# The first matrix of a graph perceptron applied before the neighbour sum, and GpSimd in the stage before it

## The chip, the cores and the metric

The kernel runs on one core of a Trainium2 chip. The metric is the device time of one execution in microseconds (us). A core has five engines with instruction streams of their own: TensorE (PE, matrix products into PSUM; PEld are its weight loads), VectorE (DVE), ScalarE (ACT), GpSimd (POOL) and SyncE (SP, which here only issues DMAs). They meet only where one waits for a semaphore of another.

## The reference

Four graph layers follow each other over the same 6250 nodes of 256 features and 106,250 edges, each followed by x = layernorm(x + layer(x)): an attention layer, a perceptron over neighbour sums, a layer of two attentions, and a sum with relation weights. The change concerns the end of the first layer and the second:

```python
agg = jax.ops.segment_sum(h[src], dst, num_segments=h.shape[0])
z = (1.0 + eps) * h + agg
z = jax.nn.relu(z @ W1 + b1) @ W2 + b2
r = z + h
ln = (r - mu) * jax.lax.rsqrt(var + LN_EPS) * gamma + beta
return jax.nn.relu(ln)
```

A sum over neighbours and a product with W1 may be exchanged: z @ W1 equals (1 + eps)(h @ W1) plus the sum of the rows of h @ W1 over the neighbours.

## The kernel before

Nodes lie in 49 blocks of 128 (BLOCKS), seven blocks to a group (GROUP), seven groups (GROUPS). `g.X` keeps all node features in SBUF, `g.sums` the sums of a pass over the edges. `graph_layers` runs one stage after the other with a barrier of all engines between them. Four stages matter.

- The attention pass `aggregate_attention` (twice more in the program), which leaves `g.sums` with weighted sums and denominators.
- The gap stage, `finish_first` with the helper class `Attended` (tiles named sb_f): SP loads each group's own rows from the table in HBM (`load`, L1250); a product with the node's own head weights (`scale_on_scalar`, L1290, 28 instructions of 64 columns) goes to T; DVE adds the sums (L1301), multiplies by the reciprocal denominators (L1302), adds to `g.X` (L1352) and takes the statistics of the layer norm (`Norm.spread`, L546 to L551); ACT takes the root (L556), DVE makes the factors (`factors`, L561, L562), ACT normalises (`apply`, L570). SP stores each normalised group as `node_rows` (L1329), behind which the next load of own rows is queued.
- The second pass, `aggregate` (tag a1): POOL gathers 831 tiles of 128 rows of `node_rows` by edge (L1163), up to HOLD = 57 of them ahead; PE multiplies each by a one-hot matrix (L1188) that DVE makes (L1198), and DVE adds the result to `g.sums` (L1216), which it has cleared (L1220).
- The perceptron. DVE makes z (`make_z`, L1755). PE turns a block (L1633), ACT copies it (L1687), PE multiplies with W1 (L1644), ACT applies bias and ReLU (L1695), PE multiplies with W2 (L1655), ACT copies the result out (L1704); DVE adds h + b2 (L1774), then comes the first norm `ln1`, gamma, beta, ReLU and the addition to `g.X` (L1785 to L1787), the second norm `ln2`, and the `Projection` of the next attention (L632, L641, L653, L666, L669), stored in `gat_rows`. PE and ACT take `layers` of a group and then the projection of the group two behind. PSUM slots are two per kind (SL = 2).

In all of them the order on each engine is that of the written program, with no scheduler. The helpers `Norm` and `Projection` serve other stages too and stay as they are. In the gap stage SP's loop reads:

```python
for c, (a, z) in enumerate(cuts):
    if c + 2 < GROUPS:
        at.load(sp, c + 2)
    sp.wait_ge(ln.applied, c + 1)
```

## Time and profile before

| | us |
|---|---|
| median of 3 runs | 6866.55 |
| lowest and highest | 6865.47, 6869.27 |
| the profiled execution | 6870.9 |
| its span in the profile | 6869.1 |
| gap stage, first SP issue to next stage's first gather | 1276.11 to 1395.56 |
| second pass, from there to the perceptron's first issue | 1395.56 to 2443.62 |
| perceptron, to the next stage's first gather | 2443.62 to 2717.06 |

Times in the trace count from the start of the span. The three stages are 1441 us of it; the rest is the layout stage, three attention passes and the last layer, which the change leaves alone. A busy time is no bound by itself: within a stage, the wait that ends last is what counts, and the timeline shows it. Names such as ps_mlp_pt or sb_f_t are PSUM and SBUF tiles of the kernel.

### The profile page before, as it was taken

What the parts mean: (1) busy time and instruction counts of PE and PEld (TensorE: products, weight loads), DVE (VectorE), ACT (ScalarE), POOL (GpSimd) and SP (SyncE); (2) the same over time, 40 slices, a digit from 0 to 9 for tenths busy, and PEclk for the clock granted to TensorE, in tenths of its full rate; (3) what the DMA queues carried; (4) which work ended last, traced back from release to release, by engine and by line L of the source; (5) the groups of instructions that cost most, each with busy time, mean ns of one, the idle gap of its engine ahead of it and who ended that gap; (6) DMA issues with size and microseconds to landing.
All of it is one profiled execution on the core that took longest, in us unless ns stands there. A gap on an engine that the chain in (4) does not pass through costs nothing. (4 is left out here: it accounts for less than half of the span.)

```text
span 6869.1 us, 97168 instructions
## 1 busy us (share of the span) xinstructions
PE 4703.5 (68%) x17079; PEld 3304.1 (48%) x17079; DVE 4329.2 (63%) x14950; ACT 3220.5 (47%) x12358; POOL 4107.2 (60%) x4331
## 2 busy tenths in 40 slices
PE   5777777345556565777777667777779998655554
PEld 4444444133333354444444444444458886333332
DVE  4788888755555554787778777787761101555555
ACT  3777777600000034788888577777753332000001
POOL 2777777167777711777777277777720002777775
PEclk8777777677787787777777777777789999777877
DMA  5555555333333311444444444454444444333333
GB/s 162 161 162 162 164 163 162 101 108 106 106 106 106 106 40 53 138 138 138 137 139 139 132 135 138 138 140 138 137 140 164 159 152 134 106 106 106 106 106 115
DMA packets 432045, 884.38 MB, mean 129 GB/s; under 512 B 81889, under 2 KB 262957, under 8 KB 431437
## 3 DMA queue, kind: packets, MB, share of 16 engines
q0 software_dynamic: 207024, 581.79, 30.7%
q1 hardware_dynamic: 217505, 289.36, 13.0%
q10 hardware_dynamic: 6924, 6.92, 0.3%
q8 instruction: 178, 2.92, 0.2%
q14 instruction: 414, 3.39, 0.2%
HBM read 710.50 MB, written 168.96 MB: 128 GB/s over the span
## 5 line engine op out<-in xcount | busy, mean ns | idle before, releaser
L810 POOL DMA_INDIRECT sb_a_rows<-gat_rows,sb_src_rows x2637 | 2516.7, 954 | 1281.4 <-issue 1272.9
L911 ACT ACTIVATE sb_a_rows<-sb_a_rows,sb_a_ex 128x65 f32<-128x65 f32 x10548 | 2546.9, 335 | 5.7
L881 PE MATMUL ps_a_psum<-sb_a_rows,sb_a_onehot 128*128 128x268 f32 x5274 | 2004.0, 527 | 411.2 <-DVE sb_a_onehot L923 247.0
L1188 PE MATMUL ps_a_psum<-sb_a_rows,sb_a_onehot 128*128 x3516 | 1215.8, 502 | 1001.4 <-ACTq L1173 509.9
L881 PEld LDWEIGHTS ps_a_psum<-sb_a_rows,sb_a_onehot 128*128 128x128 f32 x5274 | 1224.5, 254 | 944.9 <-DVE sb_a_onehot L923 671.3
L1188 PEld LDWEIGHTS ps_a_psum<-sb_a_rows,sb_a_onehot 128*128 128x128 f32 x3516 | 816.9, 247 | 1399.7 <-issue 1267.8
L1163 POOL DMA_INDIRECT sb_a_rows<-relation_rows,sb_tile_rows x831 | 787.0, 947 | 997.0 <-SPq L1148 744.1
L942 DVE TENSOR_TENSOR sb_sums<-sb_sums,ps_a_psum 128x268 f32 x2460 | 1054.2, 429 | 37.2 <-PE ps_a_psum L881 20.4
L1163 POOL DMA_INDIRECT sb_a_rows<-node_rows,sb_tile_rows x831 | 786.6, 947 | 407.4 <-issue 226.9
L923 DVE TENSOR_SCALAR sb_a_onehot<-sb_iota_f,sb_place 128x128 f32<-128x128 f32 x2637 | 804.9, 306 | 37.3 <-issue 34.1
L1478 PE MATMUL ps_rel_py<-sb_rel_w,sb_rel_xt 128*128 128x256 f32 x3136 | 687.2, 380 | 1.8 <-ACT sb_rel_out L1493 1.8
L854 PE MATMUL ps_a_pnode<-sb_scores,sb_a_turned 128*128 x2655 | 350.1, 193 | 434.3 <-issue 377.5
L1478 PEld LDWEIGHTS ps_rel_py<-sb_rel_w,sb_rel_xt 128*128 128x128 f32 x3136 | 593.6, 191 | 81.3 <-ACT sb_rel_out L1493 2.2
L1202 DVE TENSOR_SCALAR sb_a_onehot<-sb_iota_f,sb_place,sb_edge_w 128x128 f32<-128x128 f32 x879 | 324.1, 369 | 426.4 <-POOLq L1153 198.9
L854 PEld LDWEIGHTS ps_a_pnode<-sb_scores,sb_a_turned 128*128 128x128 bf16 x2655 | 266.4, 101 | 591.4 <-issue 524.2
L1216 DVE TENSOR_TENSOR sb_sums<-sb_sums,ps_a_psum 128x256 f32 x879 | 370.6, 422 | 236.9 <-PE ps_a_psum L1188 224.8
L1687 ACT ACTIVATE sb_mlp_zt<-ps_mlp_pt 128x256 f32<-128x256 f32 x49 | 17.9, 380 | 1065.9 <-PE ps_mlp_pt L1633 1065.9
L1216 DVE TENSOR_TENSOR sb_x<-sb_x,ps_a_psum 128x256 f32 x879 | 370.6, 422 | 227.4 <-PE ps_a_psum L1188 217.1
L556 ACT ACTIVATE sb_end_std<-sb_end_std 128x7 f32<-128x7 f32 x7 | 1.4, 197 | 1060.8 <-DVE sb_end_std L551 1060.8
L1493 ACT ACTIVATE sb_rel_out<-ps_rel_py 128x512 f32<-128x512 f32 x392 | 233.8, 597 | 434.6 <-PE ps_rel_py L1478 434.6
L906 ACT ACTIVATE sb_a_ex<-sb_a_alpha 128x124 f32<-128x124 f32 x177 | 54.3, 307 | 794.2 <-DVE sb_a_alpha L1052 794.2
L1198 DVE TENSOR_SCALAR sb_a_onehot<-sb_iota_f,sb_place 128x128 f32<-128x128 f32 x879 | 268.9, 306 | 235.9 <-issue 176.7
(208 smaller groups left out, 3424.5 us busy)
## 6 DMA issues: line engine op xcount, KB each, us to landing
relation_rows<-sb_rel_out SPq DMA_DIRECT2D x98, 1024.0 KB, 4.4
sb_a_turned<-edge_to_node SPq DMA_DIRECT2D x118, 480.0 KB
sb_a_rows<-gat_rows,sb_src_rows POOLq DMA_INDIRECT x2637
sb_a_places<-places_in_block SPq DMA_DIRECT2D x59, 480.0 KB
edge_to_node<-sb_a_turned SPq DMA_DIRECT2D x59, 480.0 KB
gat_rows<-sb_p_rows SPq DMA_DIRECT2D x21, 938.0 KB, 4.3
sb_f_own_rows<-gat_rows SPq DMA_DIRECT2D x20, 938.0 KB
sb_a_rows<-node_rows,sb_tile_rows POOLq DMA_INDIRECT x831
```

Of the source, the lines that this page charges most:

```text
L810: pool.indirect_dma_start(out=G[:, q % SLOTS, k, :], out_offset=None, in_=g.table, in_offset=bass.IndirectOffsetOnAxis(ap=g.rows[:, q * K ...
L854: last = nc.tensor.matmul(p_node[:, k * 6 * HEADS:(k + 1) * 6 * HEADS], turned01[:, k * P:(k + 1) * P], g.scores[:, bass.ds(blk[k], 1), :, ...
L881: nc.tensor.matmul(p_sum[:, k % OHS, 0:ROW], onehot[:, k % OHS, :], G[:, b, k, :], start=True, stop=True).then_inc(summed, 1)
L911: last = act.activation(part, part, ACT.Copy, scale=ex[:, b, k * HEADS + h:k * HEADS + h + 1])
L923: dve.tensor_scalar(onehot[:, k % OHS, :], g.iota_f[:, :], g.place[:, bass.ds(s, 1)], None, ALU.is_equal)\
L942: dve.tensor_tensor(acc, acc, p_sum[:, k % OHS, 0:ROW], ALU.add)\
L1163: pool.indirect_dma_start(out=G[:, t % HOLD, :], out_offset=None, in_=table, in_offset=bass.IndirectOffsetOnAxis(ap=rows[:, t:t + 1], axis ...
L1188: nc.tensor.matmul(p_sum[:, k % OHS, 0:DIM], onehot[:, k % OHS, :], flat(G[:, bass.ds(slot[k], 1), :]), start=True, stop=True).then_inc(su ...
L1198: dve.tensor_scalar(onehot[:, k % OHS, :], g.iota_f[:, :], g.place[:, bass.ds(s, 1)], None, ALU.is_equal)\
L1202: dve.tensor_scalar(onehot[:, k % OHS, :], g.iota_f[:, :], g.place[:, bass.ds(s, 1)], weights[:, bass.ds(s, 1)], ALU.is_equal, ALU.mult).t ...
L1216: dve.tensor_tensor(acc, acc, p_sum[:, k % OHS, 0:DIM], ALU.add)\
L1478: last = self.nc.tensor.matmul(self.p_y[:, n % self.BANKS, r * DIM:(r + 1) * DIM], self.xT[:, j % 2, f * P:(f + 1) * P], self.w3[:, f, n * ...
```

## The change

The product with W1 moves from the perceptron into the gap stage. `finish_first` normalises a group, PE turns it (p_t, four slots) and multiplies with W1 (p_y, four slots), and DVE copies the result into `g.sums`, from where SP stores it as `node_rows`; all loads of own rows are issued ahead of the stores. The product of own rows with head weights moves from ACT to POOL, one instruction per group. The second pass gathers rows of h @ W1, and `g.sums`, which already holds each node's own row, is multiplied by 1 + eps and given b1 by DVE in place of being cleared. The perceptron begins with the ReLU, which ACT takes with its copy of the turned block, keeps h + b2 in R, adds each block's product to it on DVE, and runs in ten ticks of one group: layer of group t, first norm of group t-1, second norm of t-2, projection of t-3, mixed block by block on PE and ACT. The projection has turning slots of its own in PSUM.

Line numbers below are those of each version. On VectorE in the gap stage, one group before (the factors are those of the group behind it):

```order
L1301 TENSOR_TENSOR sb_f_t<-sb_f_t,sb_sums 128x1792
L1302 TENSOR_TENSOR sb_f_t<-sb_f_t,sb_f_den 128x1792
L1352 TENSOR_TENSOR sb_x<-sb_x,sb_f_t 128x1792
L561 RECIPROCAL sb_f_inv<-sb_f_std 128x7
L562 SCALAR_TENSOR_TENSOR sb_f_shift<-sb_f_mv,sb_f_inv 128x7
L546 BN_STATS sb_f_stats<-sb_x 128x6 x7
L549 BN_AGGR sb_f_mv<-sb_f_stats 128x2 x7
L551 TENSOR_SCALAR sb_f_std<-sb_f_mv 128x7
```

And one of the later groups now, on the same engine:

```order
L1325 TENSOR_TENSOR sb_f_t<-sb_f_t,sb_sums 128x1792
L1326 TENSOR_TENSOR sb_f_t<-sb_f_t,sb_f_den 128x1792
L1429 TENSOR_TENSOR sb_x<-sb_x,sb_f_t 128x1792
L546 BN_STATS sb_f_stats<-sb_x 128x6 x7
L549 BN_AGGR sb_f_mv<-sb_f_stats 128x2 x7
L551 TENSOR_SCALAR sb_f_std<-sb_f_mv 128x7
L561 RECIPROCAL sb_f_inv<-sb_f_std 128x7
L562 SCALAR_TENSOR_TENSOR sb_f_shift<-sb_f_mv,sb_f_inv 128x7
L1422 COPY sb_sums<-ps_f_py 128x256 x7
```

The factors stand directly behind the statistics, and seven copies out of PSUM, of the group two behind, stand ahead of the next group's additions.

On VectorE in a middle tick of the perceptron now, from the additions out of PSUM to those ahead of gamma (ps_mlp_pz is the product with W2):

```order
L1774 TENSOR_TENSOR sb_mlp_r<-sb_mlp_r,ps_mlp_pz 128x256
L546 BN_STATS sb_mlp_n_stats<-sb_mlp_r 128x6 x7
L549 BN_AGGR sb_mlp_n_mv<-sb_mlp_n_stats 128x2 x7
L551 TENSOR_SCALAR sb_mlp_n_std<-sb_mlp_n_mv 128x7
L1774 TENSOR_TENSOR sb_mlp_r<-sb_mlp_r,ps_mlp_pz 128x256 x2
L561 RECIPROCAL sb_mlp_n_inv<-sb_mlp_n_std 128x7
L562 SCALAR_TENSOR_TENSOR sb_mlp_n_shift<-sb_mlp_n_mv,sb_mlp_n_inv 128x7
L1774 TENSOR_TENSOR sb_mlp_r<-sb_mlp_r,ps_mlp_pz 128x256
L546 BN_STATS sb_mlp_n_stats<-sb_x 128x6 x7
L549 BN_AGGR sb_mlp_n_mv<-sb_mlp_n_stats 128x2 x7
L551 TENSOR_SCALAR sb_mlp_n_std<-sb_mlp_n_mv 128x7
L1774 TENSOR_TENSOR sb_mlp_r<-sb_mlp_r,ps_mlp_pz 128x256 x2
```

Both statistics of a tick stand between the seven additions (one, two, one, two and one more behind gamma), where before one operation on a whole group added the bias (L1774) and both statistics stood free.

The diff at its core:

```diff
+            @block.sync
+            def _(sp):
+                if b1 is not None:
+                    sp.dma_start(bias[:, :], b1.partition_broadcast(P)).then_inc(vecs_in, 16)
+                    sp.dma_start(one_eps[:, :], eps.partition_broadcast(P)).then_inc(vecs_in, 16)
...
-                if into is not g.X:
-                    dve.memset(into[:, :, 0:DIM], 0.0)
-                    dve.drain()
                 dve.wait_ge(added, OHS)
                 for k in range(AHEAD):
                     make_onehot(0, k)
+                if b1 is not None:
+                    dve.wait_ge(vecs_in, 32)
+                    dve.tensor_scalar(one_eps[:, :], one_eps[:, :], 1.0, None, ALU.add)\
+                        .then_inc(begun, 1)
+                    dve.wait_ge(begun, 1)
+                    for c in range(GROUPS):
+                        own = into[:, group_of(c), 0:DIM]
+                        dve.scalar_tensor_tensor(
+                            out=own, in0=own, scalar=one_eps[:, 0:1],
+                            in1=bias[:, :].unsqueeze(1).to_broadcast([P, GROUP, DIM]),
+                            op0=ALU.mult, op1=ALU.add).then_inc(begun, 1)
+                    dve.wait_ge(begun, 1 + GROUPS)
...
+    def scale_on_gpsimd(self, pool, c):
+        pool.wait_ge(self.rows_in[c % 2], 16 * (c // 2 + 1))
+        pool.tensor_tensor(self.heads(self.T, c), self.heads(self.own_rows, c, 1, CH + 1),
+                           self.wide(self.self_w, c), ALU.mult).then_inc(self.scaled, 1)
...
+    TS = 4
...
+                sp.dma_start(w1[:, :, :], W1.rearrange("(k p) n -> p k n", p=P)).then_inc(w1_in, 16)
+                for c in range(2, GROUPS):
+                    at.load(sp, c)
                 for c, (a, z) in enumerate(cuts):
-                    if c + 2 < GROUPS:
-                        at.load(sp, c + 2)
-                    sp.wait_ge(ln.applied, c + 1)
+                    sp.wait_ge(evac, z)
                     sp.dma_start(g.nodes[a * P:z * P, :].rearrange("(b p) d -> p b d", p=P),
-                                 g.X[:, a:z, :]).then_inc(stored, 16)
+                                 g.sums[:, a:z, 0:DIM]).then_inc(stored, 16)
                 sp.wait_ge(stored, 16 * GROUPS)
+            @block.tensor
+            def _(pe):
+                pe.wait_ge(w1_in, 16)
+                for n in range(BLOCKS + 2):
+                    if n < BLOCKS:
+                        if n % GROUP == 0:
+                            pe.wait_ge(ln.applied, n // GROUP + 1)
+                        if n >= TS:
+                            pe.wait_ge(copied, n - TS + 1)
+                        for i in range(2):
+                            last = nc.tensor.transpose(p_t[:, n % TS, i * P:(i + 1) * P],
+                                                       g.X[:, n, i * P:(i + 1) * P], g.ident[:, :])
+                        last.then_inc(turned, 1)
+                    if n >= 2:
+                        m = n - 2
+                        pe.wait_ge(copied, m + 1)
+                        if m >= TS:
+                            pe.wait_ge(evac, m - TS + 1)
+                        for i in range(2):
+                            last = nc.tensor.matmul(p_y[:, m % TS, 0:DIM],
+                                                    xT[:, m % TS, i * P:(i + 1) * P], w1[:, i, :],
+                                                    start=(i == 0), stop=(i == 1))
+                        last.then_inc(mult, 1)
+            @block.gpsimd
+            def _(pool):
+                pool.wait_ge(at.weights_ok, 1)
+                for c in range(GROUPS):
+                    if c >= 2:
+                        pool.wait_ge(summed, c - 1)
+                    at.scale_on_gpsimd(pool, c)
             @block.scalar
             def _(act):
-                act.wait_ge(at.weights_ok, 1)
+                def copies(c):
+                    for n in range(*cuts[c]):
+                        act.wait_ge(turned, n + 1)
+                        if n >= TS:
+                            act.wait_ge(mult, n - TS + 1)
+                        act.activation(xT[:, n % TS, :], p_t[:, n % TS, 0:DIM], ACT.Copy)\
+                            .then_inc(copied, 1)
                 for c in range(GROUPS + 2):
-                    if c < GROUPS:
-                        if c >= 2:
-                            act.wait_ge(summed, c - 1)
-                        at.scale_on_scalar(act, c)
-                    if c >= 2:
-                        ln.apply(act, c - 2, *cuts[c - 2], x)
                     if 1 <= c <= GROUPS:
                         ln.root(act, c - 1, *cuts[c - 1])
+                        ln.apply(act, c - 1, *cuts[c - 1], x)
+                    if c >= 2:
+                        copies(c - 2)
             @block.vector
             def _(dve):
                 w = Own(own)
+                def evacuate(c):
+                    for n in range(*cuts[c]):
+                        dve.wait_ge(mult, n + 1)
+                        dve.tensor_copy(g.sums[:, n, 0:DIM], p_y[:, n % TS, 0:DIM]).then_inc(evac, 1)
                 at.weights(dve, w)
-                for c, (a, z) in enumerate(cuts):
-                    w.step(dve, at.average(dve, w, c))
-                    dve.tensor_tensor(g.X[:, a:z, :], g.X[:, a:z, :], at.value(c), ALU.add)\
-                        .then_inc(summed, 1)
-                    if c:
-                        ln.factors(dve, w, c - 1, *cuts[c - 1])
-                    dve.wait_ge(summed, c + 1)
-                    ln.spread(dve, w, a, z, x)
-                ln.factors(dve, w, GROUPS - 1, *cuts[GROUPS - 1])
+                for c in range(GROUPS + 2):
+                    if c < GROUPS:
+                        a, z = cuts[c]
+                        w.step(dve, at.average(dve, w, c))
+                        dve.tensor_tensor(g.X[:, a:z, :], g.X[:, a:z, :], at.value(c), ALU.add)\
+                            .then_inc(summed, 1)
+                        dve.wait_ge(summed, c + 1)
+                        ln.spread(dve, w, a, z, x)
+                        ln.factors(dve, w, c, a, z)
+                    if c >= 2:
+                        evacuate(c - 2)
...
+                def turn(n):
+                    if n >= SL:
+                        pe.wait_ge(copied, n - SL + 1)
+                    for i in range(2):
+                        last = nc.tensor.transpose(p_t[:, n % SL, i * P:(i + 1) * P],
+                                                   g.sums[:, n, i * P:(i + 1) * P], g.ident[:, :])
+                    last.then_inc(turned, 1)
+                def multiply(n):
+                    pe.wait_ge(copied, n + 1)
+                    if n >= SL:
+                        pe.wait_ge(evac, n - SL + 1)
+                    for i in range(2):
+                        last = nc.tensor.matmul(p_z[:, n % SL, 0:DIM], hT[:, n % SL, i * P:(i + 1) * P],
+                                                w2[:, i, :], start=(i == 0), stop=(i == 1))
+                    last.then_inc(mult, 1)
+                for t in range(TICKS):
+                    if t == 0:
+                        pe.wait_ge(w2_in, 16)
+                    if t == 3:
+                        pe.wait_ge(pr.ready, 1)
+                    if t >= 3:
+                        pe.wait_ge(ln2.applied, t - 2)
                     for k in range(GROUP + 1):
+                        n, m = t * GROUP + k, (t - 3) * GROUP + k
+                        if t < GROUPS and k < GROUP:
+                            turn(n)
+                        if t >= 3 and k < GROUP:
+                            pr.turn(pe, m, g.X[:, m, :])
+                        if t < GROUPS and k:
+                            multiply(n - 1)
+                        if t >= 3 and k:
+                            pr.multiply(pe, m - 1)
...
+                def copy(n):
+                    act.wait_ge(turned, n + 1)
+                    if n >= SL:
+                        act.wait_ge(mult, n - SL + 1)
+                    act.activation(hT[:, n % SL, :], p_t[:, n % SL, 0:DIM], ACT.Relu)\
+                        .then_inc(copied, 1)
+                for t in range(TICKS):
+                    one, two = 0 <= t - 1 < GROUPS, 0 <= t - 2 < GROUPS
+                    if t == 3:
+                        act.wait_ge(pr.ready, 1)
                     for k in range(GROUP + 1):
+                        n, m = t * GROUP + k, (t - 3) * GROUP + k
+                        if t < GROUPS and k < GROUP:
+                            copy(n)
+                        if t >= 3 and k < GROUP:
+                            pr.copy(act, m)
+                        if k == 1 and one:
+                            ln1.root(act, t - 1, *span(t - 1))
+                        if k == 3 and one:
+                            ln1.apply(act, t - 1, *span(t - 1), r)
+                        if k == 5 and two:
+                            ln2.root(act, t - 2, *span(t - 2))
+                        if t >= 3 and k:
+                            pr.evacuate(act, m - 1)
+                    if two:
+                        ln2.apply(act, t - 2, *span(t - 2), x)
...
+                def keep(c):
+                    dve.tensor_tensor(group(c), g.X[:, slice(*span(c)), :], every(0), ALU.add)\
+                        .then_inc(kept, 1)
+                def evacuate(c, k):
+                    n = c * GROUP + k
+                    if k == 0:
+                        dve.wait_ge(kept, c + 1)
+                    dve.wait_ge(mult, n + 1)
+                    dve.tensor_tensor(r(n), r(n), p_z[:, n % SL, 0:DIM], ALU.add).then_inc(evac, 1)
+                def with_gamma(c):
                     dve.wait_ge(ln1.applied, c + 1)
+                    w.step(dve, dve.tensor_tensor(group(c), group(c), every(1), ALU.mult))
+                def with_beta(c):
+                    w.step(dve, dve.tensor_tensor(group(c), group(c), every(2), ALU.add))
+                def add(c):
+                    xs = g.X[:, slice(*span(c)), :]
+                    dve.scalar_tensor_tensor(out=xs, in0=group(c), scalar=0.0, in1=xs, op0=ALU.max,
+                                             op1=ALU.add).then_inc(used, 1)
+                dve.wait_ge(vecs_in, 16 * 3)
+                keep(0)
+                for t in range(TICKS):
+                    layer, one, two = t < GROUPS, 0 <= t - 1 < GROUPS, 0 <= t - 2 < GROUPS
+                    for k in range(GROUP):
+                        if layer:
+                            evacuate(t, k)
+                        if k == 0 and one:
+                            dve.wait_ge(evac, t * GROUP)
+                            ln1.spread(dve, w, *span(t - 1), r)
+                        if k == 2 and one:
+                            ln1.factors(dve, w, t - 1, *span(t - 1))
+                        if k == 3 and two:
+                            dve.wait_ge(used, t - 1)
+                            ln2.spread(dve, w, *span(t - 2), x)
+                        if k == 5 and one:
+                            with_gamma(t - 1)
+                        if k == 5 and two:
+                            ln2.factors(dve, w, t - 2, *span(t - 2))
+                        if k == 6 and one:
+                            with_beta(t - 1)
+                            add(t - 1)
+                    if t + 1 < GROUPS:
+                        if t:
+                            dve.wait_ge(used, t)
+                        keep(t + 1)
+                    if t == 0:
+                        pr.prepare(dve)
```

## Rows read from the trace of the kernel before

**Rows 1.** Busy us per stage: window, length, PE, PEld, DVE, ACT, POOL, granted clock, DMA.
```profile
1275.00:1395.00 120.00, 0.00 (x0) 0.00 (x0) 69.22 (x147) 73.70 (x253) 0.00 (x0) 0.51 0.35 110
1395.00:2443.00 1048.00, 601.00 (x1758) 405.26 (x1758) 570.17 (x1759) 0.00 (x0) 786.63 (x831) 0.79 0.37 105
2443.00:2717.00 274.00, 187.77 (x980) 156.17 (x980) 139.06 (x303) 148.30 (x456) 0.00 (x0) 0.83 0.10 31
```

**Rows 2.** Waits in the gap: engine, line, releaser; us in total, times, longest.
```profile
DVE sb_f_t L1301 <- ACT sb_f_t L1290: 39.2, 5, 8.5
ACT sb_f_t L1290 <- DMA sb_f_own_rows<-gat_rows: 37.8, 5, 7.7
```

**Rows 3.** Timeline of the gap: start, duration, engine, line, operation, idle before.
```profile
1276.11 12.11 SPq L1250 DMA_DIRECT2D sb_f_own_rows<-gat_rows  x3
...
1281.05 13.47 ACT L1290 ACTIVATE sb_f_t<-sb_f_own_rows,sb_f_self_w 128x64 f32<-128x64 f32 x56 [7.73 <-DMA sb_f_own_rows<-gat_rows]
1287.98 2.03 DVE L1301 TENSOR_TENSOR sb_f_t<-sb_f_t,sb_sums 128x1792 f32<-128x1792 f32 x1 [8.52 <-ACT sb_f_t L1290]
1290.04 2.02 DVE L1302 TENSOR_TENSOR sb_f_t<-sb_f_t,sb_f_den 128x1792 f32<-128x1792 f32 x1
...
1382.05 2.38 DVE L546 BATCH_NORM_STATS2 sb_f_stats<-sb_x 128x6 f32<-128x256 f32 x7
...
1385.08 0.17 DVE L551 TENSOR_SCALAR sb_f_std<-sb_f_mv 128x7 f32<-128x7 f32 x1
...
1386.29 3.55 ACT L570 ACTIVATE sb_x<-sb_x,sb_f_shift,sb_f_inv 128x256 f32<-128x256 f32 x7 [0.47 <-DVE sb_f_shift L562]
1395.56 0.94 POOL L1163 DMA_INDIRECT sb_a_rows<-node_rows,sb_tile_rows  x1 [154.57 <-SPq L1148]
```

**Rows 4.** Second pass: timeline, and DVE's addition as a group of the page.
```profile
1397.44 10.51 DVE L1220 MEMSET sb_sums<- 128x12544 f32 x1 [11.19 <-issue]
...
2434.09 0.95 POOL L1163 DMA_INDIRECT sb_a_rows<-node_rows,sb_tile_rows  x1 [0.30 <-issue]
...
2443.62 0.34 SPq L1607 DMA_DIRECT2D sb_mlp_eps<-L_gnn_eps  x1
...
L1216 DVE TENSOR_TENSOR sb_sums<-sb_sums,ps_a_psum 128x256 f32 x879 | 370.6, 422 | 236.9 <-PE ps_a_psum L1188 224.8
```

**Rows 5.** Waits in the perceptron: VectorE's longest.
```profile
DVE sb_mlp_r L1785 <- ACT sb_mlp_r L570: 56.4, 7, 9.4
```

**Rows 6.** Timeline of the perceptron: the multiplication by gamma in two neighbouring groups.
```profile
2549.37 2.02 DVE L1785 TENSOR_TENSOR sb_mlp_r<-sb_mlp_r,sb_mlp_vec 128x1792 f32<-128x1792 f32 x1 [9.37 <-ACT sb_mlp_r L570]
...
2586.19 2.02 DVE L1785 TENSOR_TENSOR sb_mlp_r<-sb_mlp_r,sb_mlp_vec 128x1792 f32<-128x1792 f32 x1 [9.37 <-ACT sb_mlp_r L570]
```

**Rows 7.** Timeline of TensorE: a product after a pause, and at full pace.
```profile
2559.32 2.13 PE L641 MATMUL ps_p_py<-sb_p_wx,sb_p_yt 128*128 128x264 f32 x4 [6.22 <-ACT sb_p_yt L653]
...
2672.86 0.38 PE L632 MATMUL ps_mlp_pt<-sb_ident,sb_x 128*128 128x128 f32 x2
2673.08 1.06 PE L641 MATMUL ps_p_py<-sb_p_wx,sb_p_yt 128*128 128x264 f32 x4
2673.97 0.38 PE L632 MATMUL ps_mlp_pt<-sb_ident,sb_x 128*128 128x128 f32 x2
```

**Rows 8.** The same product on VectorE in other stages; GpSimd's select.
```profile
L1280 DVE TENSOR_TENSOR sb_f_t<-sb_f_own_rows,sb_f_self_w x15: 691/2025/2026, 3856.6 to 5489.3; 128x1792 f32<-128x1792 f32 x13, 128x512 f32<-128x512 f32 x1, 128x1280 f32<-128x1280 f32 x1
...
L223 POOL TENSOR_SCALAR_AFFINE_SELECT sb_ident<-sb_ident 128x128 f32<-128x128 f32 x1 | 0.3, 292 | 0.2 <-POOL sb_ident L221 0.2
```

**Rows 9.** Timeline: start and last part of the perceptron.
```profile
2452.59 0.15 DVE L1764 TENSOR_SCALAR sb_mlp_eps<-sb_mlp_eps 128x1 f32<-128x1 f32 x1 [12.18 <-DMA sb_mlp_vec<-L_gnn_beta]
...
2461.06 2.03 DVE L1761 TENSOR_TENSOR sb_mlp_with_b<-sb_x,sb_mlp_vec 128x1792 f32<-128x1792 f32 x1
...
2695.28 3.55 ACT L570 ACTIVATE sb_x<-sb_x,sb_mlp_n_shift,sb_mlp_n_inv 128x256 f32<-128x256 f32 x7 [0.47 <-DVE sb_mlp_n_shift L562]
...
2710.57 0.18 ACT L669 ACTIVATE sb_p_v<-ps_p_py 128x8 f32<-128x8 f32 x1
```

201 lines of the change are left out of this document (26 added, 175 removed).

## The prediction

> **What bounds the kernel now.** I read first the busy time by stage [rows 1]: between the attention pass and the second pass lies a gap stage of about 120 us in which TensorE (PE) does nothing, and behind the second pass the perceptron of about 274 us, in which no engine is busy for more than 188. Then the waits. In the gap VectorE (DVE) waits 39.2 us for ScalarE's (ACT) products and these wait 37.8 us for the load of own rows [rows 2], which SyncE queues behind a wait for the normalisation of an earlier group. In the perceptron DVE waits 56.4 us for ACT, 9.4 us at a time, once per group [rows 5]. So both stages are chains between engines; one group of seven blocks costs the perceptron 36.8 us in its middle [rows 6]. The second pass is another matter: GpSimd (POOL) starts gathers from 1395.56 to 2434.09, 1.25 us apart for all 831, so this stage ends with the last gather whatever DVE and PE do [rows 3, 4].
>
> **The second pass: 0.** The cleared sums (10.5 us of DVE, [rows 4]) give way to a small load (4.9 us from issue to first use, as for own rows [rows 3]) and seven operations on 1792 columns, 2.06 us each [rows 3]: DVE starts adding about 20 us after the first gather, not 12. Its two operations of a step take 570.17 / 879 = 0.65 us [rows 1] against 1.25 between gathers, so it has caught up after (20 - 2) / 0.6 = 30 gathers, some 40 us in, and the first gather that needs a freed slot is the 58th, 71 us in. If each of the seven operations held back one gather, 7 x 0.8 = 6 us would be lost; the clearing held back none [rows 4], so I take 0 and keep 0 to 6.
>
> **The gap stage: 16 us longer.** Before, it runs from 1276.11 to the next stage's first gather at 1395.56 [rows 3]. After:
> - Own rows arrive as before, at 1281.05. POOL's product of one group is not in the trace of before. DVE did the same product elsewhere in 2.03 us; ACT needs 13.47 for two groups, 6.7 for one; POOL's own read-and-write row is 292 ns for 128 columns, which is 4.1 us for 1792 [rows 8, 3]. I take 4.1, from POOL's row, between 2.0 and 6.7. DVE could then start at 1285.15.
> - POOL goes straight on to the second group while DVE reads its first. Whether they disturb each other no row shows: 0 to 4.1 us, once. Both read two tiles at the same time and nothing orders them, so I take the upper end: 1289.3. Later products start when DVE begins its statistics, where 4.24 us pass until the factors are done [rows 3], and are covered to that length.
> - DVE per group: three passes at 2.06 and those 4.24 = 10.4 us [rows 3]. Two groups: 1310.1.
> - From the third group on, DVE also copies seven results of the new product out of PSUM, inside its own order (0.35 to 0.42 us each, like its additions from there [rows 4]). Here is the hidden price. There are four result slots, so PE can be only four blocks ahead: it stands before the fifth product until DVE makes the first copy, and DVE then waits for three products and two turns of PE. At PE's fast pace (product 0.89, turn 0.22 [rows 7]) this is 0.4 + 3 x 0.89 + 2 x 0.22 + 0.6 = 4.1 us; at half of it 7.2. PE has been idle about 5 us at that point; after 6.2 us idle the same four matmuls take 2.13 us that take 1.06 otherwise [rows 7], and the granted clock of a stretch without work is 0.51 against 0.83 in the perceptron [rows 1]. I take 4.1 for the third group, when PE has just worked, and 6.0 for the other four: 10.4 + 4.1 + 4 x 16.4 = 80.1, to 1390.2.
> - Then PE still has 14 products and 12 turns: 14 x 0.89 + 12 x 0.22 = 15.1, and 0.6 for the last copy: 1405.9. Before, the last normalisation ended at 1389.84 and the next gather came 5.72 later [rows 3]; so now it comes at 1411.6. **+16.1 us**, although the waits for loads are gone. Best case: product 2.0, no disturbance, fast clock throughout, -2; worst: product 6.7, which with mutual exclusion also holds DVE's factors five times, slow clock, +40.
>
> On the disturbance the rows are silent. The Trainium skill (SBUF — State Buffer, Who interferes with whom) says that a vector instruction with two SBUF inputs and a GpSimd instruction that reads SBUF exclude each other for the whole instruction; no run here shows it yet, and by it the one wait is 4.1 us and not 0, 4 us of the sum. The same skill (GPSIMD Engine Reference, Elementwise — side-by-side cycle accounting) prices a two-input product of 2048 columns at 4497 ns, by which an estimate for 1792 is 3.9 us and the sum would be 0.4 lower.
>
> **The perceptron: 52 us shorter.** Removed are 392 matmuls of the first matrix with their 98 ReLU passes and 49 copies, seven operations that make z, and seven that add the bias; added are 49 additions out of PSUM on DVE (0.42 us each, [rows 4]). From SyncE's first issue to the last projected block it took 2710.75 - 2443.62 = 267.1 us [rows 4, 9]. After, with U the stage's start:
> - Tick 0. DVE waited until U + 9.0 for the vectors [rows 9]; now the last one needed is the fourth issue, at U + 1.4, and with 4.9 us to land [rows 3] DVE starts at 6.5, sets up R (2.06), adds seven blocks, for the most part as PE delivers them, to 15.3, then R of group 1 and the preparation of the next weights, 2.06 + 4.2 (of the 8.47 us between the two rows of DVE the first operation and two z, 4.3, are taken off [rows 9]): 21.6.
> - Ticks 1 and 2 are one chain: addition 0.4, statistics 3.2, root 0.35, ACT's copy 0.4 (between its 0.24 for 64 columns and 0.51 for 256 with scale and shift [rows 3]), product 2.0 at slow pace with its hand-over, additions and factors 0.8, normalisation on ACT 3.6, copy 0.4, product 2.0, addition 0.4, product 1.75, addition 0.4, gamma 2.06, addition 0.4, beta, add and next R 6.2: 24.4 each. DVE is through at 70.4; ACT's last normalisation, which releases PE, ends 3.0 earlier: 67.4.
> - Ticks 3 to 6. From PE's release: DVE is free at 3.0; addition, statistics and root bring it to 6.95; ACT's overdue copies, a product, addition and factors to 9.6; normalisation to 13.2; then three blocks remain, each with its product and a projection, 3 x 2 x 1.11 = 6.7 [rows 7], with hand-overs 20.4; the second normalisation 3.55: 24. PE has then been idle 4 us, so part of the next tick runs slow: 25.5, against 36.8 [rows 6]. Ends: 23.8 if never slow, 28 if slow for 8 us. Four ticks: 169.4.
> - Tick 7: both normalisations of the end, 18; tick 8: a projection of 11.9 and 3.55, 15.4; tick 9: 11.9 as before (2698.83 to 2710.75 [rows 9]). Last block at 214.7: **-52.4 us**. With tick lengths from 23.8 to 28, and a few microseconds either way at the start: -60 to -42.
>
> **Sum:** 16.1 + 0 - 52.4 = -36.3. The profiled execution took 6870.9 us and would take 6834.6; the median shown, 6866.55, becomes 6830.2.
>
> **Rivals.**
> A. The gap stage loses next to nothing: PE stays fast between its bursts (its pauses may be short enough) and POOL does not disturb DVE. Then it costs +2: 4.1 and not 6.0 in four groups (-8), no wait at the start (-4), a little at the end. 6816. For it: pauses of 2 us in the perceptron often left the pace fast; against: here they are nearer 5.
> B. The perceptron's tick is longer. It holds eight hand-overs, and ACT must take every root in its fixed place, before copies that PE waits for. At 28 us a tick: +10; with one more microsecond in each short tick, 6843. Against: all operations are known rows.
> C. POOL's product takes 6.7 and shuts DVE out: 2.6 twice at the start, 2.6 at each of five factors, 18 in all: 6848. That is the skill's exclusion rule with a long product; for it the rule stated above, against it POOL's row of 292 ns.
> D. Slower than before: the same mechanism at the place where POOL writes each product, if it takes three times its row's rate (28 strips of 64 columns, one input spread out). Each microsecond over 4.1 counts seven times; from 9.3 us the gain is gone, at 12 it is 6885. No row of POOL is anywhere near.
>
> **Chances.** Forecast, within 8 us of 6830: 0.45. A 0.2, B 0.2, C 0.06. A small gain or none, from several of the costs at their upper ends: 0.05. D 0.04. A measurement of this kernel tells 0.2%, 13.7 us, from no change: faster by more 0.88, within 0.07, slower 0.05. The range takes in A to most of C: 6812 to 6853.
>
> **What would show it.** The first gather of the second pass near 1412, with PE's pauses before the fifth product of each group and DVE's copies waiting for PE; POOL's seven products near 4 us; gathers 1.25 us apart as before; in the perceptron DVE's gamma multiplications 25 us apart and the stage 52 shorter. I am wrong if the copies in the gap do not wait, if POOL's products stretch DVE's passes in every group, or if the gamma multiplications stand over 29 us apart.

## The result, and the profile of the changed kernel

| | kernel before | changed kernel |
|---|---|---|
| time, median (lowest to highest) | 6866.91 us (6865.47 to 6869.27) | 6828.28 us (6825.60 to 6830.49) |
| profiled execution: time, span | 6870.9, 6869.1 us | 6830.5, 6828.7 us |
| gap stage: first load of own rows to first gather | 119.5 us | 135.9 us |
| second pass: first gather to the next stage's first issue | 1048.1 us | 1054.0 us |
| perceptron: that issue to VectorE's last cast of scores | 267.2 us | 204.0 us |

The changed kernel takes 0.994 of the time before, 95% interval 0.9928 to 0.9953: 38.6 us less, where 36.3 were forecast (6828.3 against 6830.2). The three stages give +16.4, +5.9 and -63.2, together -40.9; the two spans differ by 40.4. The forecast had +16.1, 0 and -52.4. So the total is close partly by luck: a cost of 5.9 that was left at 0 took back half of the error of a gain that was set 10.8 too small.

The busy time by stage answers to [rows 1] (window, length, PE, PEld, DVE, ACT, POOL, granted clock, DMA). TensorE now works 68 us in the gap, and 136 in the perceptron where it worked 188:

```profile
1275.00:1410.00 135.00, 68.44 (x294) 55.48 (x294) 92.26 (x196) 45.14 (x106) 22.45 (x7) 0.76 0.31 100
1410.00:2466.00 1056.00, 582.97 (x1758) 399.85 (x1758) 572.95 (x1766) 0.00 (x0) 792.56 (x831) 0.81 0.36 104
2466.00:2675.00 209.00, 135.87 (x588) 108.72 (x588) 129.32 (x337) 101.78 (x308) 0.00 (x0) 0.84 0.12 38
```

The longest waits of the gap that matter here answer to [rows 2]. The waits for loads by ScalarE are gone. What came in their place is TensorE waiting for VectorE before a product, and VectorE waiting for TensorE's product in turn:

```profile
DVE sb_sums L1422 <- PE ps_f_py L1385: 27.9, 29, 1.7
...
PE ps_f_py L1385 <- DVE sb_sums L1422: 26.8, 5, 6.4
...
DVE sb_f_t L1325 <- POOL sb_f_t L1304: 5.3, 1, 5.3
```

The timeline of the gap, answering to [rows 3]:

```profile
1281.50 6.38 POOL L1304 TENSOR_TENSOR sb_f_t<-sb_f_own_rows,sb_f_self_w 128x1792 f32<-128x1792 f32 x2 [40.63 <-DMA sb_f_own_rows<-gat_rows]
...
1284.85 4.91 DVE L1325 TENSOR_TENSOR sb_f_t<-sb_f_t,sb_sums 128x1792 f32<-128x1792 f32 x1 [5.28 <-POOL sb_f_t L1304]
...
1317.04 0.26 DVE L551 TENSOR_SCALAR sb_f_std<-sb_f_mv 128x7 f32<-128x7 f32 x1
...
1318.21 0.38 ACT L1405 ACTIVATE sb_f_xt<-ps_f_pt 128x256 f32<-128x256 f32 x1 [0.70 <-PE ps_f_pt L1376]
1318.49 0.20 ACT L556 ACTIVATE sb_f_std<-sb_f_std 128x7 f32<-128x7 f32 x1
...
1319.05 1.41 DVE L1422 COPY sb_sums<-ps_f_py 128x256 f32<-128x256 f32 x4
...
1323.26 2.02 DVE L1325 TENSOR_TENSOR sb_f_t<-sb_f_t,sb_sums 128x1792 f32<-128x1792 f32 x1
...
1333.30 1.41 DVE L1422 COPY sb_sums<-ps_f_py 128x256 f32<-128x256 f32 x4
...
1333.86 2.05 PE L1385 MATMUL ps_f_py<-sb_f_w,sb_f_xt 128*128 128x256 f32 x4 [6.22 <-DVE sb_sums L1422]
...
1340.18 2.02 DVE L1325 TENSOR_TENSOR sb_f_t<-sb_f_t,sb_sums 128x1792 f32<-128x1792 f32 x1
...
1405.59 0.42 DVE L1422 COPY sb_sums<-ps_f_py 128x256 f32<-128x256 f32 x1 [0.44 <-PE ps_f_py L1385]
```

Three things are to be seen. GpSimd's first two products took 6.38 us together, 3.2 each, and VectorE's first pass beside the second of them took 4.91 us where the same pass takes 2.02 elsewhere: it was held until the product ended at 1287.9. No semaphore orders these two, so engines also meet elsewhere than at semaphores. Then the copies: in the group at 1333.30 four of them run one behind the other without a wait, and the other three wait for a product each; TensorE stood for 6.22 us before the fifth product, and the first four matmuls after that took 2.05 us. From the first copy's start to the next group's start (1340.18) it is 6.9 us. In the third group, where TensorE had stood for 1.44 us only, it is 4.2 (1319.05 to 1323.26). Last, the third group's copies began 1.2 us late, for a reason that the forecast had not: ScalarE stood in a copy that waited for TensorE at 1318.21, so its root came at 1318.49, where VectorE's input for it had been there since 1317.3.

The start of the second pass, answering to [rows 4]:

```profile
1412.09 0.98 POOL L1166 DMA_INDIRECT sb_a_rows<-node_rows,sb_tile_rows  x1 [62.48 <-SPq L1151]
...
1414.30 14.06 DVE L1238 SCALAR_TENSOR_TENSOR sb_sums<-sb_sums,sb_a_eps,sb_a_bias 128x1792 f32<-128x1792 f32 x7
1414.63 2.58 POOL L1166 DMA_INDIRECT sb_a_rows<-node_rows,sb_tile_rows  x1 [0.30 <-issue]
1417.51 1.69 POOL L1166 DMA_INDIRECT sb_a_rows<-node_rows,sb_tile_rows  x1 [0.31 <-issue]
...
1427.49 1.69 POOL L1166 DMA_INDIRECT sb_a_rows<-node_rows,sb_tile_rows  x1 [0.30 <-issue]
1429.48 0.94 POOL L1166 DMA_INDIRECT sb_a_rows<-node_rows,sb_tile_rows  x1 [0.30 <-issue]
```

Beside the seven operations with two inputs from SBUF a gather takes 1.69 us (the first of them 2.58) and not 0.95, and gathers start 2.0 us apart and not 1.25. From the third gather (1414.63) to the tenth (1429.48) pass 14.85 us, where seven gathers take 8.75: 6.1 us are lost, and the stage, which ends with its last gather, is 5.9 longer.

The perceptron, answering to [rows 6] and [rows 9]: the multiplication by gamma in two neighbouring groups, TensorE's releases by the second normalisation, and VectorE's last cast:

```profile
2554.77 0.69 PE L1693 MATMUL ps_mlp_pt<-sb_ident,sb_sums 128*128 128x128 f32 x2 [3.98 <-ACT sb_x L570]
...
2572.60 2.02 DVE L1778 TENSOR_TENSOR sb_mlp_r<-sb_mlp_r,sb_mlp_vec 128x1792 f32<-128x1792 f32 x1
...
2596.59 2.02 DVE L1778 TENSOR_TENSOR sb_mlp_r<-sb_mlp_r,sb_mlp_vec 128x1792 f32<-128x1792 f32 x1
...
2626.77 1.12 PE L632 MATMUL ps_p_pt<-sb_ident,sb_x 128*128 128x128 f32 x4 [3.98 <-ACT sb_x L570]
...
2644.31 1.12 PE L632 MATMUL ps_p_pt<-sb_ident,sb_x 128*128 128x128 f32 x4 [3.97 <-ACT sb_x L570]
...
2659.26 0.66 PE L632 MATMUL ps_p_pt<-sb_ident,sb_x 128*128 128x128 f32 x4 [3.97 <-ACT sb_x L570]
...
2670.06 0.21 DVE L698 CAST sb_scores<-sb_p_v 128x56 bf16<-128x56 f32 x1 [12.07 <-ACT sb_p_v L669]
```

Gamma comes every 24.0 us, against 36.8 before. The releases at 2554.77 and 2626.77 are three ticks apart, 24.0 each.

### The profile page after: what moved, and what is told of

Its sections match the earlier page's. It is cut to its first block and busy times, and to the rows that moved or that the text cites. A ratio compares the mean times of both kernels' runs of the same rounds, so it can differ in the third digit from the quotient of the medians.

```text
span 6828.7 us, 96771 instructions
## 1 busy us (share of the span) xinstructions
PE 4711.4 (69%) x16981; PEld 3317.1 (49%) x16981; DVE 4344.3 (64%) x15040; ACT 3146.0 (46%) x12064; POOL 4138.1 (61%) x4338
## 3 DMA queue, kind: packets, MB, share of 16 engines
q0 software_dynamic: 207024, 581.79, 30.4%
## 5 line engine op out<-in xcount | busy, mean ns | idle before, releaser
L881 PE MATMUL ps_a_psum<-sb_a_rows,sb_a_onehot 128*128 128x268 f32 x5274 | 2031.2, 534 | 381.9 <-DVE sb_a_onehot L923 210.1
L1197 PE MATMUL ps_a_psum<-sb_a_rows,sb_a_onehot 128*128 x3516 | 1174.6, 489 | 932.9 <-ACTq L1182 610.5
L1730 ACT ACTIVATE sb_mlp_ht<-ps_mlp_pt 128x256 f32<-128x256 f32 x49 | 18.2, 385 | 1083.3 <-PE ps_mlp_pt L1693 1082.2
```

The lines of the kernel that those rows point to most:

```text
L881: nc.tensor.matmul(p_sum[:, k % OHS, 0:ROW], onehot[:, k % OHS, :], G[:, b, k, :], start=True, stop=True).then_inc(summed, 1)
L1197: nc.tensor.matmul(p_sum[:, k % OHS, 0:DIM], onehot[:, k % OHS, :], flat(G[:, bass.ds(slot[k], 1), :]), start=True, stop=True).then_inc(su ...
```

## The experiments

Each kernel ran beside the kernel before on its own chip, so times are compared by their ratio, and parts by the stage lengths of the trace. The changed kernel stands first for comparison.

| kernel | median us | ratio to before (95%) | gap | second pass | perceptron |
|---|---|---|---|---|---|
| changed kernel | 6828.3 | 0.994 (0.9928 to 0.9953) | 135.9 | 1054.0 | 204.0 |
| loads ahead of stores, alone | 6840.6 | 0.9956 (0.9939 to 0.9972) | 89.0 | 1048.1 | 266.8 |
| the same, with GpSimd's products | 6851.8 | 0.9972 (0.9961 to 0.9984) | 100.6 | 1047.9 | 267.4 |
| products on VectorE | 6838.8 | 0.9947 (0.993 to 0.9963) | 140.3 | 1054.2 | 204.1 |
| products on ScalarE | 6844.2 | 0.9965 (0.9951 to 0.9979) | 148.9 | 1053.5 | 204.6 |
| GpSimd held back | 6831.4 | 0.9938 (0.9921 to 0.9955) | 132.2 | 1054.1 | 203.9 |
| six result slots | 6816.7 | 0.9914 (0.9897 to 0.993) | 120.6 | 1055.1 | 202.8 |
| seven operations that begin the sums left out | 6823.3 | 0.9931 (0.9915 to 0.9948) | 134.9 | 1048.6 | 205.7 |
| 56 operations more on VectorE | 6841.8 | 0.9958 (0.9941 to 0.9974) | 136.0 | 1064.7 | 203.6 |
| one block ahead in the perceptron | 6831.7 | 0.9939 (0.9922 to 0.9955) | 136.1 | 1054.2 | 203.5 |
| ScalarE empties PSUM in the gap | 6799.3 | 0.9898 (0.9882 to 0.9915) | 115.7 | 1048.3 | 202.7 |
| the same, one block ahead | 6802.0 | 0.9902 (0.9886 to 0.9919) | 114.1 | 1049.0 | 203.7 |

The perceptron's length varies by one or two microseconds between kernels that are the same there; smaller differences of it mean nothing.

### The parts of the change, on the kernel before

Two kernels are built from the one before and leave the first matrix in the perceptron. In the first only SyncE's order changes:

```diff
-                at.load(sp, 0)
-                at.load(sp, 1)
-                for c, (a, z) in enumerate(cuts):
-                    if c + 2 < GROUPS:
-                        at.load(sp, c + 2)
+                for c in range(GROUPS):
+                    at.load(sp, c)
+                for c, (a, z) in enumerate(cuts):
                     sp.wait_ge(ln.applied, c + 1)
```

> The kernel before, with one edit in the gap stage: SyncE issues all loads of own rows ahead of the stores, so that a load no longer queues behind a wait for a normalisation. Products stay on ScalarE. Theory: per group ScalarE then has two roots and normalisations beside a product of 6.7 us, 6.7 + 0.35 + 3.55 = 10.6 us, close to VectorE's 10.05 plus waits; the stage of 119.5 us becomes about 6.7 + 7 x 11 + 10 = 94, -25 us against the kernel before, 6842. Rival (the loads are not what ScalarE waits for last, since a tile of own rows is only free when its product is done): under 8 us are gained.

The gap fell from 119.5 to 89.0 us, where 94 were expected. VectorE waited for ScalarE's products 39.2 us before [rows 2], and here:

```profile
DVE sb_f_t L1301 <- ACT sb_f_t L1290: 9.1, 2, 8.6
```

So this reordering of SyncE's queue alone gives 28 to 30 us (6840.6 us against 6868.9 for the kernel before on the same chip, and 30.4 in the gap), with no new engine and no matrix moved. The rival fell.

The second kernel adds the changed kernel's GpSimd part, and takes ScalarE's products out:

```diff
+            @block.gpsimd
+            def _(pool):
+                pool.wait_ge(at.weights_ok, 1)
+                for c in range(GROUPS):
+                    if c >= 2:
+                        pool.wait_ge(summed, c - 1)
+                    at.scale_on_gpsimd(pool, c)
...
-                    if c < GROUPS:
-                        if c >= 2:
-                            act.wait_ge(summed, c - 1)
-                        at.scale_on_scalar(act, c)
```

> The kernel before, with two edits in the gap stage: loads of own rows ahead of the stores, and GpSimd takes their products; the perceptron's first matrix stays where it was. Theory: VectorE starts as in the changed kernel (first pass to 1289.8) and then needs 10.05 us per group, 70 us to 1357, the last normalisation ends at 1361, next gather 1367: -29 us against 1395.56, whole time 6838. So the move of the first matrix gives the rest, 6828 - 6838 = -10: it costs the gap 45 us and the second pass 6, and gives 63 back in the perceptron. Rival (the GpSimd products only help where TensorE works too): less than 15 us gained, and the move alone is worth over 20.

The gap was to fall by 29 us and fell by 19: it is 11.6 us longer than with ScalarE's products. The timeline shows why:

```profile
1302.78 0.19 DVE L561 RECIPROCAL sb_f_inv<-sb_f_std 128x7 f32<-128x7 f32 x1
1302.94 3.21 POOL L1286 TENSOR_TENSOR sb_f_t<-sb_f_own_rows,sb_f_self_w 128x1792 f32<-128x1792 f32 x1 [6.15 <-DVE sb_x L1359]
1303.01 3.17 DVE L562 SCALAR_TENSOR_TENSOR sb_f_shift<-sb_f_mv,sb_f_inv 128x7 f32<-128x7 f32 x1
...
1352.87 0.17 DVE L562 SCALAR_TENSOR_TENSOR sb_f_shift<-sb_f_mv,sb_f_inv 128x7 f32<-128x7 f32 x1
```

In this order of VectorE the factors of a group come one group later, just after the addition that releases GpSimd. The small operation for the shift, seven columns and two inputs, takes 3.17 us beside GpSimd's product and 0.17 without it (1352.87); the reciprocal ahead of it has one input and takes 0.19. This happens four times, 4 x 3.0 = 12.0 us, which accounts for the difference of 11.6. A short operation with two inputs waits for the whole product of GpSimd. In the changed kernel the same operation comes 0.5 us after the product's end, so nothing is lost there but the one wait at the start.

What then is the move of the first matrix worth? Against the kernel with loads ahead it costs the gap 47 us and the second pass 6, and gives 63 in the perceptron: -10 by the stages, and -10 by the medians against the kernel before on the same chip (38.6 us less, against 28.3). The intervals of the two ratios overlap, so it is the stages that show this gain. Against the second kernel the move is worth 22 us by the stages, so the rival's "over 20" came out and its "less than 15" did not.

### GpSimd's product against its two rivals

In the changed kernel, the products on VectorE:

```diff
+                        at.scale_on_vector(dve, c)
                         w.step(dve, at.average(dve, w, c))
```

> The changed kernel, with the products of own rows on VectorE (2.03 us each) and nothing on GpSimd in the gap. Theory: VectorE's order sets the first two groups and GpSimd's product is hidden behind VectorE's statistics, so each group now costs 2.0 us more (10.05 becomes 12.1), seven times +14.2. The start gains: the first pass of the average begins at 1283.1 and is not held for 2.9 us by a GpSimd product, -4.6. The wait for TensorE before the second copy of a group stays 7.0 us from copies' start to end, since TensorE stands before its fifth product until VectorE copies the first. Stage +9.6 us against the changed kernel, whole time about 6838. Rival (TensorE's stage sets the pace from the third group on): only the first groups feel it, and the time stays within 1 us of 6828, with copies that end 2 us sooner after their start.

```profile
1341.62 0.42 DVE L1414 COPY sb_sums<-ps_f_py 128x256 f32<-128x256 f32 x1 [1.62 <-PE ps_f_py L1385]
...
1359.76 0.42 DVE L1414 COPY sb_sums<-ps_f_py 128x256 f32<-128x256 f32 x1 [0.66 <-PE ps_f_py L1385]
```

The gap grew by 4.4 us, between the two. The first groups are as the theory says: their own products start at 1282.47, 1294.50 and 1306.53, 12.0 us apart, where the changed kernel has 10.05. In the later groups the starts are 19.2, 18.1 and 17.6 us apart, against 17.0: there VectorE waited less for the last copies (1.62 us before the seventh at 1341.62, 0.66 at 1359.76), so that up to 1.4 us a group came back. Neither reading holds over all seven groups.

The products on ScalarE, ahead of the root of the group before:

```diff
+                    if c < GROUPS:
+                        if c >= 2:
+                            act.wait_ge(summed, c - 1)
+                        at.scale_on_scalar(act, c)
                     if 1 <= c <= GROUPS:
                         ln.root(act, c - 1, *cuts[c - 1])
```

> The changed kernel, with the products of own rows on ScalarE as before (6.8 us per group), ahead of the root of the group before, and loads as in the changed kernel. Theory: each root now comes at 6.8 us after VectorE has added a group and not at 3.1, VectorE's factors wait 3.7 us in six groups, TensorE stands at its fifth product all the same, +22 us, 6850: here GpSimd earns its place, although without TensorE's work in the stage ScalarE was the better one by 12 us. Rival (VectorE's wait for TensorE takes the delay in, because the copies then find more done): under +6 us, 6834.

```profile
1316.04 0.17 DVE L551 TENSOR_SCALAR sb_f_std<-sb_f_mv 128x7 f32<-128x7 f32 x1
...
1318.32 6.78 ACT L1314 ACTIVATE sb_f_t<-sb_f_own_rows,sb_f_self_w 128x64 f32<-128x64 f32 x28
...
1325.23 0.20 DVE L561 RECIPROCAL sb_f_inv<-sb_f_std 128x7 f32<-128x7 f32 x1 [9.02 <-ACT sb_f_std L556]
```

The gap grew by 13.0 us, between theory and rival and 9 short of the theory. The waits were not 3.7 us in six groups: in the third group the root came 9.0 us after VectorE's input for it, and later ones cost about 2.0 each. The sum of VectorE's waits for the root is 16.8 us. So GpSimd's part is worth 13 us against ScalarE and 4 against VectorE where TensorE works in the stage, and is a loss of 12 where it does not.

Then GpSimd held back until VectorE has added the group before:

```diff
-                    if c >= 2:
-                        pool.wait_ge(summed, c - 1)
+                    if c >= 1:
+                        pool.wait_ge(summed, c)
```

> The changed kernel, with one wait more for GpSimd: the product of group c starts only when VectorE has added group c-1, so that GpSimd never works while VectorE runs an operation with two SBUF inputs. Theory (the two exclude each other): the first pass of the average takes 2.03 us and not 4.91, later products (3.2 us) are hidden behind the statistics and factors (3.9 us), -2.9 us in the gap, whole time 6825.4. Rival (the first pass is long for another reason, as being first after a wait): it stays at 4.9 us and nothing is gained.

```profile
1285.21 2.02 DVE L1325 TENSOR_TENSOR sb_f_t<-sb_f_t,sb_sums 128x1792 f32<-128x1792 f32 x1 [5.34 <-POOL sb_f_t L1304]
```

The pass takes 2.02 us, as in theory, and the gap is 3.7 us shorter; 2.9 is this pass. The other 0.8 is left of two changes behind it: the third group waits 2.58 us for its root, and not 1.43, and the next three groups stand 15.8, 16.4 and 16.8 us apart, and not 17.0. In the whole time the gain can't be told (0.9938 against 0.994). The long pass goes away with the overlap, so the rival is out.

### Result slots

The results get six slots and the turned blocks two, in place of four and four:

```diff
-        p_t = sb.ps(f"{tag}_pt", [P, TS, 512])
-        p_y = sb.ps(f"{tag}_py", [P, TS, 512])
+        p_t = sb.ps(f"{tag}_pt", [P, 2, 512])
+        p_y = sb.ps(f"{tag}_py", [P, 6, 512])
```

> The changed kernel, with six PSUM slots for the results of the first matrix and two for the turned blocks, in place of four and four, in the gap stage. Theory (the four slots are what stops TensorE before its fifth product, and so what makes VectorE wait): TensorE has six blocks of a group done when VectorE comes to the copies, the copies take about 3.0 us from the first start to the last end and not 7.0 (4.2 in the third group); four times -4.0 and once -1.2 = -17 us, whole time 6811. Rival (TensorE at its slow pace, or the two turned slots, sets 17 us per group): the idle time only moves from before the fifth product to elsewhere and at most 4 us are gained.

```profile
1331.63 2.40 DVE L1423 COPY sb_sums<-ps_f_py 128x256 f32<-128x256 f32 x7
1333.95 2.01 DVE L1325 TENSOR_TENSOR sb_f_t<-sb_f_t,sb_sums 128x1792 f32<-128x1792 f32 x1
...
1346.32 2.01 DVE L1325 TENSOR_TENSOR sb_f_t<-sb_f_t,sb_sums 128x1792 f32<-128x1792 f32 x1
```

The seven copies now take 2.3 us from first start to the next group (1331.63 to 1333.95), without a wait, and groups are 12.4 us apart where they were 17.0. The gap is 15.3 us shorter than in the changed kernel, 17 were expected. So the four slots were the hidden price that the forecast described, and TensorE's slow pace was only its multiplier: with six slots it is hidden until the last two groups' blocks, which no group of VectorE covers.

### The second pass

The first kernel leaves out the seven operations, so its sums lack the scaling and the bias:

```diff
-                    for c in range(GROUPS):
-                        own = into[:, group_of(c), 0:DIM]
-                        dve.scalar_tensor_tensor(
-                            out=own, in0=own, scalar=one_eps[:, 0:1],
-                            in1=bias[:, :].unsqueeze(1).to_broadcast([P, GROUP, DIM]),
-                            op0=ALU.mult, op1=ALU.add).then_inc(begun, 1)
-                    dve.wait_ge(begun, 1 + GROUPS)
```

> The changed kernel, with the seven operations left out that begin the sums of the second pass with the scaled own row and the first bias (so the sums lack the scaling and the bias). Theory (they are what stretches seven gathers from 1.25 to 2.0 us apart): all gathers 1.25 us apart from the first, -5.9 us, whole time 6822.4. Rival (the first gathers of this stage are 2 us apart for another reason, as the small loads or TensorE's first matmuls): the seven gathers stay 2 us apart and nothing is gained.

```profile
1412.42 0.98 POOL L1166 DMA_INDIRECT sb_a_rows<-node_rows,sb_tile_rows  x1 [61.47 <-SPq L1151]
1413.70 0.95 POOL L1166 DMA_INDIRECT sb_a_rows<-node_rows,sb_tile_rows  x1 [0.30 <-issue]
1414.95 0.95 POOL L1166 DMA_INDIRECT sb_a_rows<-node_rows,sb_tile_rows  x1 [0.30 <-issue]
```

All gathers are 1.25 us apart, and the pass is 5.4 us shorter. The seven operations are the cause. Which of their traits is it? Behind the seven the next kernel has 56 operations more; the last 49 change its sums:

```diff
+                    for c in range(GROUPS):
+                        own = into[:, group_of(c), 0:DIM]
+                        dve.tensor_scalar(own, own, 1.0, None, ALU.mult).then_inc(begun, 1)
+                    dve.wait_ge(begun, 1 + 2 * GROUPS)
+                    for c in range(GROUPS):
+                        for b in range(c * GROUP, (c + 1) * GROUP):
+                            own = into[:, b, 0:DIM]
+                            dve.tensor_tensor(own, own, bias[:, :], ALU.max).then_inc(begun, 1)
+                    dve.wait_ge(begun, 1 + 9 * GROUPS)
```

> The changed kernel, with 56 VectorE operations more behind the seven that begin the sums: first seven with one input and a constant on 1792 columns (times 1.0), then 49 with two inputs from SBUF on 256 columns (maximum with the bias, which changes the sums). Theory A (any long VectorE operation on SBUF holds back the one gather that it meets): gathers stand 2.0 us apart beside the seven one-input operations as well. Theory B (only the second SBUF input does it): 1.25 us apart beside these, and stretched again beside the 49 short ones. The 49 take about 0.35 us each; if a gather is held by one operation at most, each gather then loses at most 0.35 us (1.25 becomes 1.6 for 10 to 14 gathers, 4 us in all); if it is held by what time VectorE's port is taken, all those gathers become 2 us or longer (10 us in all). Whole time from 6828 (A false, no hold from short ones) to 6844.

```profile
1428.16 7.98 DVE L1245 TENSOR_SCALAR sb_sums<-sb_sums 128x1792 f32<-128x1792 f32 x7
1429.55 1.95 POOL L1166 DMA_INDIRECT sb_a_rows<-node_rows,sb_tile_rows  x1 [0.30 <-issue]
1431.80 1.95 POOL L1166 DMA_INDIRECT sb_a_rows<-node_rows,sb_tile_rows  x1 [0.30 <-issue]
...
1436.18 16.52 DVE L1250 TENSOR_TENSOR sb_sums<-sb_sums,sb_a_bias 128x256 f32<-128x256 f32 x49
...
1439.07 1.04 POOL L1166 DMA_INDIRECT sb_a_rows<-node_rows,sb_tile_rows  x1 [0.30 <-issue]
1440.41 1.03 POOL L1166 DMA_INDIRECT sb_a_rows<-node_rows,sb_tile_rows  x1 [0.30 <-issue]
...
1499.94 0.94 POOL L1166 DMA_INDIRECT sb_a_rows<-node_rows,sb_tile_rows  x1 [6.19 <-PE ps_a_psum L1197]
```

Beside operations with one input and a constant, 1.14 us each (7.98 / 7), gathers take 1.95 us and stand 2.25 apart, so they are held more than beside those with two inputs. Beside the 49 short operations of two inputs a gather takes 1.04 us and they stand 1.34 apart, 0.09 us lost on each. Theory B is out; the weak reading of A holds, that a gather is held about until the VectorE operation that it meets has ended, so short operations cost little. The ends agree: in the changed kernel the seven operations end every 2.0 us from 1416.3 on, and the gathers of 1414.63 and 1417.51 end 0.9 us behind the first two of these ends (1417.2 and 1419.2); beside the one-input operations gathers end 1.0 to 1.1 us behind an operation's end. The pass is 10.7 us longer than in the changed kernel. 4.5 of these are lost by the gather at 1455.08, the 27th. The rest is the row at 1499.94, the 58th gather: VectorE began its additions so late that the gathers ran out of slots, and one waited 6.19 us for TensorE to free the next. So the 57 slots cover a start of VectorE that is 20 us late, as the forecast had it, and not one that is 43 us late, as here.

### The perceptron

```diff
-                    if t >= 3:
-                        pe.wait_ge(ln2.applied, t - 2)
                     for k in range(GROUP + 1):
...
+                        if t < GROUPS and t and k == 0:
+                            multiply(n)
+                        if t >= 3 and k == 0:
+                            pe.wait_ge(ln2.applied, t - 2)
...
+                    if t + 1 < GROUPS:
+                        copy((t + 1) * GROUP)
                     if two:
                         ln2.apply(act, t - 2, *span(t - 2), x)
```

> The changed kernel, where in the perceptron TensorE turns and multiplies the first block of the next group, and ScalarE copies it, before the second normalisation of the tick and not behind it. Theory (a tick of 24.0 us is set by VectorE until it is free at 2.6 us after TensorE's release, and the first addition comes only 0.9 us after that): the first addition comes 0.9 us sooner, tick 23.1 to 23.3, gamma multiplications that far apart, -4 to -5 us in all, whole time about 6824. Rival 1 (TensorE's slow pace after its pause is what makes the tick): with the pause broken the tick falls by 1.5 or more, to 22.5, whole time 6819. Rival 2: ScalarE's copy in front delays the normalisation by 0.4 us and more than that is not won: tick 24, whole time 6828.

```profile
2546.81 2.02 DVE L1784 TENSOR_TENSOR sb_mlp_r<-sb_mlp_r,sb_mlp_vec 128x1792 f32<-128x1792 f32 x1
...
2569.96 2.02 DVE L1784 TENSOR_TENSOR sb_mlp_r<-sb_mlp_r,sb_mlp_vec 128x1792 f32<-128x1792 f32 x1
```

The middle ticks became 23.15 us, 0.9 shorter, three times out of four, as the theory says. But the stage is 203.5 us long, against 204.0: the second tick grew by 2.0 (from gamma to gamma 24.0 against 22.0) and the part behind the last gamma by 1.9 (35.4 against 33.5). So the total is that of the second rival, with the tick of the theory. For the forecast the tick is what counts: with TensorE's pause broken, a tick gets shorter by 0.9 us and not by 1.5 or more.

### A version that beats both

ScalarE empties PSUM into a tile of two groups, from which SyncE stores; VectorE makes the start of the sums from it inside the gap, and GpSimd is held back as above:

```diff
+                def out(n):
+                    c, k = divmod(n, GROUP)
+                    if k == 0 and c >= 2:
+                        act.wait_ge(put[c % 2], 16 * (c // 2))
+                        act.wait_ge(begun, c - 1)
+                    act.wait_ge(mult, n + 1)
+                    act.activation(Y[:, c % 2, k, :], p_y[:, n % TS, 0:DIM], ACT.Copy)\
+                        .then_inc(evac, 1)
...
-                    for n in range(*cuts[c]):
-                        dve.wait_ge(mult, n + 1)
-                        dve.tensor_copy(g.sums[:, n, 0:DIM], p_y[:, n % TS, 0:DIM]).then_inc(evac, 1)
+                    dve.wait_ge(evac, z)
+                    dve.scalar_tensor_tensor(
+                        out=g.sums[:, a:z, 0:DIM], in0=Y[:, c % 2, :, :], scalar=one_eps[:, 0:1],
+                        in1=bias[:, :].unsqueeze(1).to_broadcast([P, GROUP, DIM]),
+                        op0=ALU.mult, op1=ALU.add).then_inc(begun, 1)
```

> The changed kernel with three edits in the gap stage. ScalarE and not VectorE copies the first matrix's results out of PSUM, two blocks behind its other copies, into a tile of two groups from which they are stored; VectorE makes the start of the second pass's sums (scaled own row and bias) from that tile, one operation of 1792 columns per group, and the seven operations at the start of the second pass are gone; a GpSimd product waits until VectorE has added the group before. Theory: VectorE never waits for TensorE, a group takes 10.05 and from the fourth on 12.1, its last one ends at 87 us after the stage's first load, then ScalarE's last normalisation and TensorE's last 14 blocks, stage 115 us long (from first load to first gather) and not 135.9; gathers 1.25 us apart from the first, -5.4. In all -26, 6802. Rival (ScalarE, now with 14 copies and 7 normalisations per group, becomes the bound with its roots late): a group takes over 14 us, stage 125, whole time 6812.

```profile
1335.83 3.22 POOL L1304 TENSOR_TENSOR sb_f_t<-sb_f_own_rows,sb_f_self_w 128x1792 f32<-128x1792 f32 x1 [10.78 <-DVE sb_x L1454]
...
1339.58 0.17 DVE L562 SCALAR_TENSOR_TENSOR sb_f_shift<-sb_f_mv,sb_f_inv 128x7 f32<-128x7 f32 x1
...
1341.66 2.02 DVE L1325 TENSOR_TENSOR sb_f_t<-sb_f_t,sb_sums 128x1792 f32<-128x1792 f32 x1
```

The gap is 115.7 us (115 expected), gathers are 1.25 us apart again, and the whole takes 6799.3 us, ratio 0.9898 with 0.9882 to 0.9915, whose interval lies wholly below that of the changed kernel. GpSimd's product ends at 1339.05, half a microsecond ahead of the shift at 1339.58, which takes 0.17 us: the order matters. The same with the perceptron's one block ahead:

> As the version in which ScalarE empties PSUM in the gap, and in the perceptron TensorE and ScalarE work one block ahead of the second normalisation. Theory: the perceptron's ticks fall from 24.0 to 23.2 again, of which 2.4 us are left over the stage: 6799.5, and 2.4 under the other. Rival: no difference between the two, 6802.

6802.0 us: no gain, as its rival said; the step is not worth taking.

## Why the forecast was right or wrong, step by step

**The gap, +16.1, measured +16.4.** The sum is closer than its terms are, which is luck: they miss in both directions, and the misses cancel.
- GpSimd's product: 3.2 us, taken 4.1 from its select's rate (292 ns for 128 columns). The range of 2.0 to 6.7 held it.
- The disturbance at the start: taken at its upper end, 4.1; measured 2.9, about what was left of the product when VectorE's pass began. It is there, once, and it is an exclusion: with GpSimd held back it vanishes. With the product's size it puts VectorE 1.6 us ahead of the sum. The Trainium skill (SBUF — State Buffer, Who interferes with whom) states this exclusion for a vector instruction with two SBUF inputs beside a GpSimd instruction that reads SBUF; this case's rows agree, 4.91 against 2.02 us, and 3.17 against 0.17 for one of seven columns.
- VectorE's group: 10.05 us, not 10.4 (1297.79 to 1307.84 in the trace after): -2.4 us in seven.
- The third group's copies: 4.2 as forecast, but 1.2 us late, behind a root that stood in ScalarE's queue. A wait that the forecast had not.
- The other four: 6.9 to 7.0 from first copy to the next group and not 6.0; the price of the slow pace (range to 7.2) was sized between its ends and lay near the upper one. +3.8 us in four groups.
- The tail: the last 14 blocks took 14.8 us and not 15.7, and the gather came 6.1 us behind the last copy and not 5.7. All together, -1.6, -2.4, +1.2, +3.8, -0.9 and +0.4, make +0.5: first gather at 1412.09, 1411.6 forecast.

**The second pass, 0, measured +5.9.** This step failed. The text had the mechanism and its price, 7 x 0.8 = 6, as the upper end, and took the other end because the clearing of the sums [rows 4] held back no gather. The clearing writes only; the seven operations also read. One row of an operation with another set of reads was used as if it were the same. That operations which read hold gathers up, with one input or with two, is shown; that the reads and no other trait spare the clearing is not, as no run varies them alone. Without them the pass is 5.4 us shorter. The same section of the Trainium skill infers that tensor_tensor with both inputs in SBUF leaves GpSimd's making of descriptors alone. Here gathers took 1.04 us beside the 49 short operations, which are such, and 0.95 otherwise (1.69 beside the seven, another operation with two SBUF inputs), and the measurement decides.

**The perceptron, -52.4, measured -63.2.** The mechanism was right, its size was not: the gain lies outside the range of -60 to -42 that was given for this term. That range varied the tick's length and the start, and left the other parts where they were.
- VectorE starts at U + 5.9 (6.5), the second tick's first addition comes at U + 21.9 (21.6).
- Ticks 1 and 2: 23.0 and 23.3 us (24.4 each). The release for tick 3 then stands near U + 64.3 (67.4), the end of ScalarE's normalisation at 2530.4: 3.1 us sooner.
- Ticks 3 to 6: 24.0 to 24.3 us, 25.5 forecast, 5.7 us less in four. The chain worked out from the release gave 24.0, which is right; the 1.5 us that were put on it for a slow start of TensorE were wrong. The slow start is there (a tick's first product took 1.55 to 1.87 us and the next 1.03), but VectorE is busy for the first 2.6 us of the tick with R and with the group before. The first addition came 0.8 to 1.0 us after that, and in the run with TensorE ahead the tick fell by 0.9 and no more. A delay of one engine was added to a path that another one held at that time.
- Ticks 7 to 9: 17.5, 15.0 and 10.8 (18, 15.4 and 11.9), 2.0 us less. The three misses, 3.1, 5.7 and 2.0, are the 10.8.

**The rivals.** A (nothing lost in the gap) is out: VectorE waited 27.9 us for TensorE's products. B (a tick of 28) is out. C and D (a long GpSimd product) are out by 3.2 us. The exclusion that C names is real, but at 3.2 us the products end before the factors come. The kernel with GpSimd's products in the old order shows the price of C when they do not: 12 us.

## What to carry to other kernels

Ask of each operation that is put beside another engine's work what it reads and writes, and price it by a row with the same reads; "an operation of this length did no harm" says nothing where the other one only wrote. When engine A may be only as far ahead as B leaves slots, and B comes once per group, count the slots against the group: here two slots more were worth 15 us of the gap. And before a change with several parts is credited, run the cheapest part alone: reordering one queue gave 28 of the 39 us.

## What was not expected of the hardware

- A VectorE operation of seven columns with two SBUF inputs took 3.17 us beside a GpSimd product, 0.17 without; a TENSOR_SCALAR of the same size, with one input, took 0.25 to 0.26 and 0.17.
- Gathers issued by GpSimd: 0.95 us alone, 1.69 beside 2.0 us operations with two SBUF inputs, 1.95 beside 1.14 us ones with one input, 1.04 beside ones of 0.34 us (16.52 / 49).
- GpSimd's product of 128 x 1792 with one input spread out takes 3.21 us, ScalarE's in strips 6.8 and VectorE's 2.02.
- After 6.2 us idle, four matmuls of 256 columns took 2.05 us, the next 1.92, then 1.54, then 1.03; after 1.44 us idle the first four took 1.10.
